# Products of the identity with itself, put into TensorE's waits at four places of a fused block kernel

## The chip, the cores and the metric

The kernel runs on the eight NeuronCores of one Trainium2 chip. Each core has a matrix engine (TensorE, PE in the rows; PEld is its weight load), VectorE (DVE), ScalarE (ACT), GpSimd (POOL), and SyncE (SP), which here issues the DMAs. TensorE's clock is granted by the chip at one of two levels, 2.4 GHz (a share of 1.00 in the rows) or 1.2 GHz (0.50). Every core runs the same program on other data, with no exchange between cores. The metric is the time on the device in microseconds of the slowest core.

## The reference, cut to what matters

```python
x = x + 0.5 * ffn(layernorm(x))        # x: 4 batches x 1024 tokens x 128
x = x + attn(layernorm(x))
x = x + 0.5 * ffn(layernorm(x))

def attn(x):                           # 16 heads of 64
    q, k, v = split(x @ qkv_w + qkv_b); q, k = rope(q), rope(k)
    a = softmax(q @ k.T / 8)
    return merge(a @ v) @ out_w + out_b

def ffn(x):                            # 64 experts, 8 of them per token, and a shared one
    s = sigmoid(x @ gate_w.T)
    # the 4 best of 8 groups of experts, in them the 8 best experts, weights normalised x 2.5
    y = sum_e w[:, e] * ((silu(x @ Wg[e]) * (x @ Wu[e])) @ Wd[e])
    return y + (silu(x @ Wsg) * (x @ Wsu)) @ Wsd
```

## The kernel before, in words

Two cores share a batch. In the first feed-forward stage (`ffn1`, `tiles` = 8, `subs` = 2) each of them computes all 1024 tokens of its batch, since attention needs keys and values of all; in attention (`attn`) and in the second feed-forward stage (`ffn2`, `tiles` = 4, `subs` = 1) it computes its own 512. Each stage is a block of its own: five hand-written programs, one for each engine, with semaphores between them, and a barrier of all engines at its end. The order on an engine is the order in which its program is written, so an instruction that waits holds all that stand behind it.

Float32 products are made from splits: x is a high part (`x_hi`, rounded) and a rest (`x_lo`), a weight likewise, and three products high x high, low x high, high x low are summed. ScalarE makes the high parts, VectorE or GpSimd the low ones.

**A feed-forward stage** begins with the layernorm on VectorE (`layernorm`, L68 to L82). TensorE then transposes the normalised x (`transposes`, L507, with the identity `ident` as the moving operand, into the banks `turn_ps`), ScalarE takes the high part (L321), VectorE the low one (L396), and TensorE computes the routing logits (L566 to L568: 64 columns wide, three products for each 128 tokens) after a wait for `gw_split`, the split of the routing weights by GpSimd (L262), which needs a DMA of this stage. ScalarE turns the logits to scores; VectorE finds the experts in some thirty small steps, of which L482 is the last. Meanwhile TensorE computes `gate(k)` and `up(k)` for the first steps k (L511 to L513, six products of 512 columns for each k). `gate(k)` waits for ScalarE to have taken step k - 2 out of its banks (L358 and L360). At k = 6 of ffn2 TensorE transposes the routing weights (L507 again, from `ffn_tmp`), and later the weighted `down` products begin.

**Attention** begins with a layernorm of the same form. TensorE transposes x (L1169), computes k and q of the first two heads (`first_project`, L1201 to L1205), the first four of sixteen pieces of v (`project_values`, L1216 to L1218), and then goes through steps g = -9, -8, ... In the steps before 0 it computes first products of q and k for the maxima (`max_scores`, L1241), each read by VectorE (L1074), and the other pieces of v, which ScalarE copies out (counted by `v_act`). When VectorE has the maxima of the first pair of heads (`neg_done`), `turn_max` transposes them (L1251), and `scores` (L1267 to L1275) with `values` (L1285) begin. `scores(g)` writes one pair of banks, `st`, so it waits for the exponential of step g - 1.

Of the kernel before, what the change touches and what calls it, by code (L numbers as in the profile page):

```python
# [19 lines left out]
P = 128  # L20
# [39 lines left out]
def layernorm(dve, nc, x, scratch, xn, stat, seq, var_ready, std_ready, xn_ready, evacuate):  # L60

    n = x.shape[1]
    var, rstd, scr = (stat[:, i, 0:n] for i in range(3))
    flat = scratch.rearrange("p n d -> p (n d)")
    parts = flat[:, 0:6 * n].rearrange("p (n s) -> p n s", s=6)
    mean_var = flat[:, 6 * n:8 * n].rearrange("p (n s) -> p n s", s=2)
    for i in range(n):
        last = nc.vector.bn_stats(parts[:, i, :], x[:, i, :])  # L68
    seq(last)
    for i in range(n):  # L70
        last = nc.vector.bn_aggr(mean_var[:, i, :], parts[:, i, :])
    seq(last)
    nc.vector.tensor_scalar(var, mean_var[:, :, 1], EPS, None, ALU.add).then_inc(var_ready, 1)

    dve.wait_ge(std_ready, 1)
    seq(nc.vector.reciprocal(rstd, scr))
    seq(nc.vector.tensor_tensor(scr, rstd, rstd, ALU.mult))
    seq(nc.vector.tensor_tensor(scr, scr, var, ALU.mult))
    seq(nc.vector.tensor_scalar(scr, scr, -0.5, 1.5, ALU.mult, ALU.add))
    seq(nc.vector.tensor_tensor(rstd, rstd, scr, ALU.mult))  # L80
    for i in range(n):
        last = nc.vector.tensor_scalar(xn[:, i, :], x[:, i, :], mean_var[:, i, 0:1], rstd[:, i:i + 1],  # L82
                                       ALU.subtract, ALU.mult)
        if i % BLOCK == BLOCK - 1:
            last.then_inc(xn_ready, 1)
    for g in range(n // BLOCK):
        evacuate(g)


def ffn_stage(nc, sem_of, name, x_sb, w_lo, ident, ident_in, dram, cw_dram, tiles, split, load_x, store_x, arena, early_loads):  # L90

    subs = tiles // BLOCK
# [5 lines left out]
    with ExitStack() as ctx:  # L98
# [6 lines left out]
        bank = [ctx.enter_context(nc.psum_tensor(f"{name}_bank{i}", [P, BANK], F32)) for i in range(8)]  # L105
# [93 lines left out]
        turn_ps, logit_ps = y_ps, cwb_ps  # L199
# [182 lines left out]
        def _(dve):  # L382
# [11 lines left out]
            def x_low(g):  # L394
                dve.wait_ge(xt_hi, g + 1)
                nc.vector.tensor_tensor(x_lo[:, cols_of(g)], turn_ps[g][:], x_hi[:, cols_of(g)].bitcast(F32),  # L396
                                        ALU.subtract).then_inc(xt_evac, 1)

            layernorm(dve, nc, x_sb[:, 0:tiles, :], scores, xn, stat, seq, var_ready, std_ready, xn_ready, x_low)
            dve.wait_ge(const_in, 48)  # L400

# [102 lines left out]
        def _(pe):  # L504
            def transposes(dst, src, g, done):
                for i in range(BLOCK):
                    last = nc.tensor.transpose(dst[g][:, i * P:(i + 1) * P], src[:, BLOCK * g + i, :], ident[:])  # L507
                last.then_inc(done, 1)
# [46 lines left out]
                              first=n == SHARED, last=n == PAIRS - 1, skip_group_check=True).then_inc(down_done, 1)  # L555

            pe.wait_ge(ident_in, 16)
            for g in range(subs):
                pe.wait_ge(xn_ready, g + 1)
                transposes(turn_ps, xn, g, xt_done)  # L560
            pe.wait_ge(gw_split, 2)
            for g in range(subs):
                pe.wait_ge(xt_evac, g + 1)
# [67 lines left out]
V_GROUPS, V_BANKS = 2 * KB, 2  # L631
# [29 lines left out]
def attention_stage(nc, sem_of, name, x_sb, arena, early_in, ident, dram, rden_dram):  # L661

    with ExitStack() as ctx:
# [3 lines left out]
        def sem(n):  # L667
            return sem_of(f"{name}_{n}")

        def ps(n, shape):  # L670
            return ctx.enter_context(nc.psum_tensor(f"{name}_{n}", shape, F32))
# [3 lines left out]
        o_ps, misc, proj, turned = ps("o_ps", [P, BANK]), ps("misc", [P, BANK]), ps("proj", [P, BANK]), ps("turned", [P, BANK])  # L675
# [45 lines left out]
        v_done, v_act = sem("v_done"), sem("v_act")  # L721
# [284 lines left out]
        def _(dve):  # L1006
# [8 lines left out]
            def x_low(g):  # L1015
                dve.wait_ge(xt_hi, g + 1)
                nc.vector.tensor_tensor(x_lo[:, half_cols(g)], max_ps[:, g, :], x_hi[:, half_cols(g)].bitcast(F32),
                                        ALU.subtract).then_inc(xt_evac, 1)

            layernorm(dve, nc, x_sb[:], tmp, xn, stat, seq, var_ready, std_ready, xn_ready, x_low)  # L1020

            def add_bias():
# [134 lines left out]
        def _(pe):  # L1157
            misc_reads = []

            def take_misc(read, count):  # L1160

                if misc_reads:
                    pe.wait_ge(*misc_reads[-1])
                misc_reads.append((read, count))

            for g in range(KH):
                pe.wait_ge(xn_ready, g + 1)
                for i in range(BLOCK):
                    last = nc.tensor.transpose(max_ps[:, g, i * P:(i + 1) * P], xn[:, BLOCK * g + i, :], ident[:])  # L1169
                last.then_inc(xt_done, 1)  # L1170
# [72 lines left out]
                last.then_inc(max_done, 1)  # L1243

            def turn_max(U):
                pe.wait_ge(neg_done, U + 1)
                if U == 0:
                    pe.wait_ge(v_act, V_GROUPS)
                take_misc(row_done, U + 1)
                for qt in range(QT):  # L1250
                    last = nc.tensor.transpose(misc[:, qt * P:(qt + 1) * P], neg[:, qt, :], ident[:])  # L1251
                last.then_inc(fin_done, 1)
# [67 lines left out]
            for g in range(FIRST, LAST):  # L1320
                if main_at(g) is not None:
                    scores(g)
                if unit_at(g, TURN_AT) is not None:
                    turn_max(unit_at(g, TURN_AT))
                if pair_at(g) is not None:
                    max_scores(*pair_at(g))
                if g == FIRST:
                    first_project(2)
                if 0 <= g - OUT_FROM < EARLY_OUT:
                    output(g - OUT_FROM)  # L1330
                if main_at(g - 1) is not None:
                    values(g - 1)
                if back_at(g, DEN_AT) is not None:
                    denominators(back_at(g, DEN_AT))
                if item_at(g) is not None:
                    project(*item_at(g))
                for v in v_at(g):
                    project_values(v)
                if g == BIAS_AT:
                    value_bias()  # L1340
                if g == KB * UNITS:
                    denominators(UNITS - 1)
# [96 lines left out]
```

## Time and profile before

| | us |
|---|---|
| median of three runs | 558.07 |
| the three runs | 513.93, 558.07, 562.59 |
| the profiled execution | 513.26 |
| its span on the slowest core (core 7) | 511.5 |
| spans of the eight cores | 507.6 to 511.5 |
| TensorE busy on core 7 | 466.8 of 511.5 |

The profiled execution took 513.26 us, of which the slowest core's span from its first to its last instruction is 511.5. Times in the rows are from the start of a core's span. The rows are of core 7 unless they say otherwise.

### The profile page before, as it was taken

The numbers are of one execution on the slowest core, as the hardware profiler recorded it, in microseconds if no ns is written. First come the engines' busy times: TensorE is split into PE (matmuls) and PEld (weight loads), VectorE is DVE, ScalarE is ACT, GpSimd is POOL, SyncE is SP. The second block draws the span as 40 slices with busy tenths as digits, with TensorE's granted clock in tenths as the row PEclk, the third lists the DMA queues.
The fourth block names the chain that finished last, engine by engine and source line by source line (L and its number), as shares of the span: only waits on it lengthen the run. The fifth ranks groups of instructions, "written<-read, shape, count | busy, mean of one in ns | idle before, by whom it ended". The sixth has DMA issues, their size and how long they took to land. (4 is left out here: it accounts for less than half of the span.)

```text
span 511.5 us, 7108 instructions; the slowest of 8 cores (507.6 to 511.5 us)
## 1 busy us (share of the span) xinstructions
PE 466.8 (91%) x2200; PEld 299.6 (59%) x2200; DVE 363.7 (71%) x611; ACT 290.5 (57%) x473; POOL 259.8 (51%) x191
## 2 busy tenths in 40 slices
PE   1998999999999389899999999999999948999995
PEld 1875688888887255454444444444445426768883
DVE  4579887777777577778788878787951274488663
ACT  2785566666665445645565646555543327877772
POOL 1448666666664312156566666555461301366663
PEclk9998999999999789799999999999999976999999
DMA  5308367777556101111121303121100108295610
GB/s 156 83 22 208 93 153 176 173 164 172 136 129 181 27 1 41 47 26 37 37 64 30 73 21 73 27 58 33 32 18 6 21 18 236 57 290 149 149 42 21
DMA packets 30645, 44.51 MB, mean 87 GB/s; under 512 B 9168, under 2 KB 20560, under 8 KB 30480
## 3 DMA queue, kind: packets, MB, share of 16 engines
q1 hardware_dynamic: 30608, 44.06, 34.5%
q8 instruction: 18, 0.29, 0.3%
q14 instruction: 19, 0.16, 0.1%
HBM read 37.83 MB, written 0.68 MB: 75 GB/s over the span
## 5 line engine op out<-in xcount | busy, mean ns | idle before, releaser
L283 POOL TENSOR_TENSOR ffn_h_lo<-ffn_h,ffn_h_hi 128x512 fp32r<-128x512 f32 x62 | 80.6, 1300 | 59.5 <-ACT ffn_h_hi L344 59.5
L951 ACT ACTIVATE arena<-attn_st 128x1024 f32<-128x1024 f32 x64 | 65.6, 1025 | 60.0 <-PE attn_st L1275 58.5
L1074 DVE TENSOR_REDUCE attn_mx<-attn_max 128x2 f32<-128x1024 f32 x60 | 73.2, 1219 | 34.4 <-PE attn_max L1241 34.3
L511 PE MATMUL ffn_bank<-ffn_x_hi,ffn_w_hi 128*128 128x512 f32 x192 | 76.6, 399 | 0.0
L512 PE MATMUL ffn_bank<-ffn_x_hi,w_lo 128*128 128x512 f32 x192 | 76.3, 397 | 0.0
L513 PE MATMUL ffn_bank<-ffn_x_lo,ffn_w_hi 128*128 128x512 f32 x192 | 75.3, 392 | 0.0
L428 DVE TENSOR_TENSOR ffn_sgc<-ffn_bank,ffn_cw_wide 128x512 f32<-128x512 f32 x72 | 49.7, 691 | 31.8 <-ACT ffn_bank L370 30.2
L370 ACT ACTIVATE ffn_bank<-ffn_bank 128x512 f32<-128x512 f32 x72 | 41.9, 582 | 49.6 <-PE ffn_bank L513 49.3
L1285 PE MATMUL attn_o_ps<-arena,attn_vp 128*64 128x512 f32 x256 | 69.6, 622 | 0.1
L344 ACT ACTIVATE ffn_h_hi<-ffn_h 128x512 fp32r<-128x512 f32 x96 | 60.1, 626 | 16.8 <-DVE ffn_h L431 11.1
L869 POOL TENSOR_TENSOR arena<-arena 128x1024 f32<-128x1024 f32 x22 | 58.3, 2652 | 11.0 <-ACT arena L951 10.6
L431 DVE TENSOR_TENSOR ffn_h<-ffn_sgc,ffn_bank 128x512 f32<-128x512 f32 x80 | 55.0, 687 | 2.7
L511 PE MATMUL ffn_bank<-ffn_h_hi,ffn_w_hi 128*128 128x512 f32 x96 | 39.3, 409 | 4.5 <-POOL ffn_h_lo L283 3.5
L513 PEld LDWEIGHTS ffn_bank<-ffn_x_lo,ffn_w_hi 128*128 128x128 f32 x192 | 36.7, 191 | 8.7
L866 POOL TENSOR_TENSOR arena<-arena 128x1024 f32<-128x1024 f32 x8 | 19.1, 2384 | 44.5 <-PE attn_misc L1297 39.3
L511 PEld LDWEIGHTS ffn_bank<-ffn_x_hi,ffn_w_hi 128*128 128x128 f32 x192 | 36.3, 189 | 8.7 <-issue 0.4
L858 POOL TENSOR_TENSOR arena<-arena 128x512 f32<-128x512 f32 x21 | 30.7, 1464 | 20.0 <-DMA arena<-arena 19.9
L512 PEld LDWEIGHTS ffn_bank<-ffn_x_hi,w_lo 128*128 128x128 f32 x192 | 36.2, 189 | 7.8
L270 POOL TENSOR_TENSOR w_lo<-ffn_raw,ffn_w_hi 128x384 fp32r<-128x384 f32 x32 | 33.2, 1044 | 11.3 <-ACT ffn_w_hi L314 11.3
L512 PE MATMUL ffn_bank<-ffn_h_hi,w_lo 128*128 128x512 f32 x96 | 38.5, 401 | 0.0
L277 POOL TENSOR_TENSOR arena<-arena 128x512 f32<-128x512 f32 x19 | 25.7, 1369 | 24.8 <-ACT arena L358 13.7
L513 PE MATMUL ffn_bank<-ffn_h_lo,ffn_w_hi 128*128 128x512 f32 x96 | 38.0, 396 | 0.0
(225 smaller groups left out, 843.1 us busy)
## 6 DMA issues: line engine op xcount, KB each, us to landing
ffn_cw_wide<-routing SPq DMA_DIRECT2D x72, 256.0 KB, 4.4
ffn_raw<-in_w_pairs SPq DMA_DIRECT2D x64, 192.0 KB, 6.4
arena<-arena SPq DMA_DIRECT2D x84, 64.0 KB, 2.0
attn_rden<-softmax_sums SPq DMA_DIRECT2D x14, 128.0 KB, 3.2
arena<-in_rope SPq DMA_DIRECT2D x1, 1024.0 KB, 8.3
attn_w_raw<-in_w_kq SPq DMA_DIRECT2D x7, 128.0 KB, 2.4
x_sb<-in_x SPq DMA_DIRECT2D x2, 256.0 KB, 3.7
arena<-in_w_v SPq DMA_DIRECT2D x1, 512.0 KB, 9.0
```

The lines of the kernel that those rows point to most:

```text
L283: nc.gpsimd.tensor_tensor(h_lo[:, i % H_RING, :], h[:, i % H_RING, :], h_hi[:, i % H_RING, :].bitcast(F32), ALU.subtract).then_inc(lo_done, 1)
L344: nc.scalar.activation(h_hi[:, i % H_RING, :], src, ACT.Copy).then_inc(hi_done, 1)
L370: nc.scalar.activation(dst, gate_ps[k % 2][:], ACT.Silu).then_inc(silu_done, 1)
L428: nc.vector.tensor_tensor(sgc[:, b, :], silu, factor, ALU.mult).then_inc(t_done, 1)
L431: nc.vector.tensor_tensor(h[:, i % H_RING, :], sgc[:, b, :], up_ps[b][:], ALU.mult).then_inc(h_done, 1)
L511: nc.tensor.matmul(out, hi, mov_hi, start=first, stop=False, **kw)
L512: nc.tensor.matmul(out, lo, mov_hi, start=False, stop=False, **kw)
L513: return nc.tensor.matmul(out, hi, mov_lo, start=False, stop=last, **kw)
L869: nc.gpsimd.tensor_tensor(acc_p[:], acc_p[:], slot(U, kb), ALU.add).then_inc(sum_pool, 1)
L951: nc.scalar.activation(p[:, g % RING, :, :], st[:], ACT.Exp, scale=HD ** -0.5).then_inc(exp_done, 1)
L1074: nc.vector.tensor_reduce(mx[:, qt, :, kh], max_out(U, n)[:], AX.X, ALU.max).then_inc(max_read, 1)
L1285: last = nc.tensor.matmul(o_ps[i * HD:(i + 1) * HD, :], vp[:, kb, at:at + HD], p[:, g % RING, i, :], start=(kb == 0), stop=(kb == KB - 1))
```

## The change

A function `keep_busy` issues n matmuls of the identity (float32, 128 x 128) by itself into the first 128 columns of a bank that is free then. It waits for nothing of its own. It is called at four places of TensorE's program: 8 products (ffn1) and 17 products (ffn2) ahead of the first transposes; 0 (ffn1) and 8 (ffn2) between the transposes and the logits; 22 at attention's begin, ahead of its first transposes; and 7 ahead of `turn_max(0)`, where they follow a new wait, for the copy of the fifteenth piece of v, since they write `o_ps`, the bank from which that copy reads. No other engine's program changes, and no result is read from what the products write.

```diff
+WARM_FIRST, WARM_LOGITS, WARM_ATTENTION, WARM_SCORES = (17, 8), (8, 0), 22, 7
+
+def keep_busy(nc, bank, ident, n):
+    for _ in range(n):
+        nc.tensor.matmul(bank[:, 0:P], ident[:], ident[:], start=True, stop=True)
...
             pe.wait_ge(ident_in, 16)
+            keep_busy(nc, turn_ps[0], ident, WARM_FIRST[subs - 1])
             for g in range(subs):
                 pe.wait_ge(xn_ready, g + 1)
                 transposes(turn_ps, xn, g, xt_done)
+            keep_busy(nc, logit_ps[0], ident, WARM_LOGITS[subs - 1])
             pe.wait_ge(gw_split, 2)
...
+            keep_busy(nc, misc, ident, WARM_ATTENTION)
             for g in range(KH):
                 pe.wait_ge(xn_ready, g + 1)
...
             def turn_max(U):
+                if U == 0:
+                    pe.wait_ge(v_act, V_GROUPS - 1)
+                    keep_busy(nc, o_ps, ident, WARM_SCORES)
                 pe.wait_ge(neg_done, U + 1)
```

TensorE's order where attention begins, before (the names are the bank written, the stationary and the moving operand; in brackets the semaphores waited for):

```order
L600 MATMUL ffn_bank<-ident,ffn_y_t 128x128 x3
L98 UNCONDITIONAL_BRANCH
L1156 UNCONDITIONAL_BRANCH [waits barrier_Pool_Activation_PE_DVE_SP_release]
L1169 MATMUL attn_max<-ident,attn_o_t 128x128 [waits attn_xn_ready]
L1169 MATMUL attn_max<-ident,attn_o_t 128x128 x3
```

and at the same place of the changed kernel, whose line numbers are some ten higher:

```order
L611 MATMUL ffn_bank<-ident,ffn_y_t 128x128 x3
L107 UNCONDITIONAL_BRANCH
L1167 UNCONDITIONAL_BRANCH [waits barrier_Pool_Activation_PE_DVE_SP_release]
L96 MATMUL attn_misc<-ident 128x128 x22
L1181 MATMUL attn_max<-ident,attn_o_t 128x128 [waits attn_xn_ready]
L1181 MATMUL attn_max<-ident,attn_o_t 128x128 x3
```

Twenty-two products (L96) now stand between the barrier and the transposes. TensorE's order ahead of the first scores, in the changed kernel:

```order
L1230 MATMUL attn_misc<-attn_k_lo,attn_x_hi 128x512
L96 MATMUL attn_o_ps<-ident 128x128 [waits attn_v_act]
L96 MATMUL attn_o_ps<-ident 128x128 x6
L1266 MATMUL attn_misc<-ident,attn_neg 128x128 [waits attn_v_act,attn_neg_done]
L1266 MATMUL attn_misc<-ident,attn_neg 128x128 x3
```

Before, L1251 (now L1266) stood right behind L1218 (now L1230). TensorE's order at the begin of ffn2, in the changed kernel:

```order
L512 UNCONDITIONAL_BRANCH [waits barrier_Pool_Activation_PE_DVE_SP_release]
L96 MATMUL ffn_bank<-ident 128x128 [waits ident_in]
L96 MATMUL ffn_bank<-ident 128x128 x16
L516 MATMUL ffn_bank<-ident,arena 128x128 [waits ffn2_xn_ready]
L516 MATMUL ffn_bank<-ident,arena 128x128 x3
L96 MATMUL ffn_bank<-ident 128x128 x8
L577 MATMUL ffn_bank<-ffn_gw_hi,ffn_x_hi 128x64 [waits ffn2_xt_evac,ffn2_gw_split]
```

Before, the four transposes (L507) followed the barrier and the logits (L566) followed them; now 17 and 8 products stand ahead of each.

## Rows read from the trace of the kernel before

**Rows 1.** The page: busy times, and the granted clock in 40 slices

```profile
PE 466.8 (91%) x2200; PEld 299.6 (59%) x2200; DVE 363.7 (71%) x611; ACT 290.5 (57%) x473; POOL 259.8 (51%) x191
...
PEclk9998999999999789799999999999999976999999
```

**Rows 2.** The cores: span, and mean granted clock

```profile
core 1: 507.6 us, clock 0.973
core 7: 511.5 us, clock 0.962
```

**Rows 3.** Stretches of core 7: length, busy times, granted clock, DMA share, GB/s

```profile
172.70:182.90 10.20, 5.73 (x17) 4.53 (x18) 7.20 (x31) 5.39 (x8) 4.90 (x6) 0.50 0.15 36
...
210.20:217.00 6.80, 6.73 (x25) 3.00 (x21) 4.92 (x5) 3.92 (x6) 1.27 (x1) 0.50 0.17 43
...
415.00:432.10 17.10, 9.32 (x30) 7.49 (x31) 9.24 (x39) 9.68 (x15) 2.00 (x4) 0.50 0.65 172
```

**Rows 4.** The same for stretches of core 1

```profile
172.90:179.80 6.90, 3.23 (x11) 2.60 (x12) 5.24 (x25) 3.23 (x6) 3.26 (x3) 0.51 0.25 45
...
207.10:210.50 3.40, 3.40 (x16) 2.22 (x15) 2.14 (x3) 1.61 (x3) 1.27 (x1) 0.50 0.29 77
```

**Rows 5.** Timeline (start, length): DMA issues as stages open, core 7

```profile
1.79 0.50 SPq L210 DMA_DIRECT2D ident<-in_ident  x1
...
171.91 0.33 SPq L794 DMA_DIRECT2D attn_qk_bias<-in_qk_bias  x1
...
417.83 0.35 SPq L211 DMA_DIRECT2D ffn_gate_w<-in_gate_w  x1
```

**Rows 6.** The tile ident: its DMA's time to landing

```profile
DMA to landing us min/median/max: 3.9/3.9/3.9
```

**Rows 7.** Timeline of TensorE, core 7, outputs of attention: two records a product

```profile
411.96 0.39 PE L1311 MATMUL attn_proj<-arena,attn_o_t 128*128 128x128 f32 x2
412.18 0.39 PE L1311 MATMUL attn_turned<-arena,attn_o_t 128*128 128x128 f32 x2
```

**Rows 8.** Timeline of TensorE, core 7, begin of attention

```profile
177.17 2.14 PE L1169 MATMUL attn_max<-ident,attn_o_t 128*128 128x128 f32 x8 [6.29 <-DVE attn_o_t L82]
...
188.13 0.50 PE L1241 MATMUL attn_max<-attn_k_hi,attn_q_hi 64*128 64x512 f32 x2 [1.17 <-ACT attn_k_hi L929]
```

**Rows 9.** Timeline of TensorE, core 7, around the first and second maxima

```profile
208.69 0.66 PE L1251 MATMUL attn_misc<-ident,attn_neg 128*128 128x128 f32 x4 [1.95 <-DVE attn_neg L1083]
...
235.28 0.66 PE L1251 MATMUL attn_misc<-ident,attn_neg 128*128 128x128 f32 x4
```

**Rows 10.** Timeline of TensorE, core 1, the same places

```profile
176.57 2.14 PE L1169 MATMUL attn_max<-ident,attn_o_t 128*128 128x128 f32 x8 [6.29 <-DVE attn_o_t L82]
...
206.93 1.03 PE L1251 MATMUL attn_misc<-ident,attn_neg 128*128 128x128 f32 x4 [1.96 <-DVE attn_neg L1083]
...
231.78 0.66 PE L1251 MATMUL attn_misc<-ident,attn_neg 128*128 128x128 f32 x4
```

**Rows 11.** Timeline of TensorE, core 7, begins of ffn1 and ffn2

```profile
10.46 2.05 PE L507 MATMUL ffn_bank<-ident,arena 128*128 128x128 f32 x8 [10.46 <-DVE arena L82]
...
421.90 1.09 PE L507 MATMUL ffn_bank<-ident,arena 128*128 128x128 f32 x4 [4.66 <-DVE arena L82]
425.46 0.42 PE L566 MATMUL ffn_bank<-ffn_gw_hi,ffn_x_hi 128*128 128x64 f32 x1 [2.47 <-POOL ffn_gw_lo L262]
...
428.05 0.77 PE L511 MATMUL ffn_bank<-ffn_x_hi,ffn_sh_hi 128*128 128x512 f32 x1
...
438.36 0.60 PE L507 MATMUL ffn_bank<-ident,ffn_tmp 128*128 128x128 f32 x4
```

**Rows 12.** Timeline of the other engines in ffn2, core 7

```profile
423.66 0.69 DVE L396 TENSOR_TENSOR ffn_x_lo<-ffn_bank,ffn_x_hi 128x512 fp32r<-128x512 f32 x1 [1.90 <-ACT ffn_x_hi L321]
...
431.20 0.60 ACT L358 ACTIVATE arena<-ffn_bank 128x512 f32<-128x512 f32 x1
...
437.25 0.69 DVE L482 TENSOR_TENSOR ffn_tmp<-ffn_pick,ffn_wsum 128x512 f32<-128x512 f32 x1
```

## The prediction

> **What bounds the kernel now.** The first view is the page. TensorE is busy for 91% of the span and the next engine, VectorE, for 71%, and the line of the granted clock stands at nine or more tenths in most of its 40 slices of 12.8 us, but dips in slice 4, which no part of the change touches, and around slices 14, 17 and 33, 34, which are the begin of attention, its first scores and the begin of ffn2 [rows 1]. So the kernel is bound by TensorE nearly everywhere, and a stretch at half clock is bought in full wherever TensorE doesn't wait in it. The second view is the list of cores: the metric is the slowest one, core 7, 511.5 us, and core 1 with a mean clock higher by 0.011 ends 3.9 us sooner [rows 2]. The program is the same on both, so that difference is the price of the clock alone, and it is the best evidence here. The third view is the clock by stretches. On core 7 it stands at 0.50 from 172.7 to 182.9, from 210.2 to 217.0 and from 415.0 to 432.1 [rows 3]; on core 1 only from 172.9 to 179.8 and from 207.1 to 210.5 in the first two places [rows 4]. Each fall comes after TensorE idled at a stage's begin or before the first maxima, and these are the places of the change.
>
> **The price of one product.** The stages' first DMA issues show when the engines pass the barrier: 171.9 for attention and 417.8 for ffn2; the identity is issued at 1.8 in ffn1 [rows 5] and lands 3.9 later, at 5.7 [rows 6]. No product of the identity with itself is in the trace. The nearest rows are float32 products of the same 128 x 128 x 128, two records each: one follows the other by 412.18 - 411.96 = 0.22 us at full clock [rows 7], so I take 0.22 at full and 0.44 at half clock.
>
> **Attention's begin.** TensorE waits 6.29 us for VectorE's normalised x, until 177.17 [rows 8]. The 22 products fill 22 x 0.22 = 4.8 us from 171.9, to 176.7, if the clock stays at 1.00; it was still 1.00 then and fell at 172.7 [rows 3]. They delay nothing, with 0.5 us to spare. What is gained is the half clock from 177.17 to 182.9, 5.7 us. It can't all come back. Core 1 had half clock only from its first transpose at 176.57 to 179.8, 3.2 us [rows 4, 10], 2.5 us less than core 7. From first transpose to first maxima it took 206.93 - 176.57 = 30.4 us, and core 7 took 208.69 - 177.17 = 31.5 [rows 9, 10]. So 2.5 us of half clock cost 1.2, just their half. The other 3.2 us would give up to 1.6 more, but VectorE makes x in two halves there, and it, not TensorE, ends the wait for the second. I take 0.7. Sum 1.9 us for core 7, 0.7 for core 1. The bounds are 0 and 2.8, half of 5.7. The wait of 1.17 for ScalarE at 188.13 [rows 8] stays, since it is the same chain shifted.
>
> **Ahead of the first scores.** TensorE waits 1.95 us for the negated maxima [rows 9]. The 7 products take 7 x 0.22 = 1.5 of it. The new wait is for a copy by ScalarE of a piece of v; behind it stand only `turn_max(0)` and what waits for that anyway, so I cost it at nothing, up to 0.5 us if ScalarE is late. The gain is read from the same two cores again: from first to second maxima core 7 took 235.28 - 208.69 = 26.6 us with 6.8 us of half clock, core 1 took 231.78 - 206.93 = 24.9 with 3.4 [rows 3, 4, 9, 10]. 3.4 us of half clock cost 1.7, again their half. The last 3.4 us could give another 1.7. But between `scores(0)` and `scores(1)` there is nothing to fill the wait for ScalarE's exponential, so a fast TensorE waits there; I take 1.0. Sum 2.7 us for core 7, 1.0 for core 1, with bounds of 1.7 and 3.4 on core 7.
>
> **ffn2.** The stage opens at 417.8 with the clock at 0.50 since 415.0. Transposes start at 421.90, logits at 425.46 after a wait for GpSimd, and the large products at 428.05 [rows 11]. Seventeen products need 17 x 0.44 = 7.5 us at half clock and don't fit into the 4.1 us until 421.90. In attention's begin the clock came back 5.7 us after the first transpose on core 7 and 3.2 on core 1, in ffn2 4.0 us after 428.05. With 4.0 it is back at 421.8, with 9 products done, and the other 8 take 1.8: the transposes start at 423.6, 1.7 us late. They take 0.55 instead of 1.09 and end at 424.15, 1.15 late. From their end at 423.0 to the end of the low half (423.66 + 0.69 = 424.35 [rows 12]) it took 1.35, so the logits can start at 425.5. The 8 products behind the transposes run to 424.15 + 1.8 = 425.9, and the logits start 0.45 late. These take 428.05 - 425.46 = 2.6 us at half clock; at full clock 1.3, to 427.2, 0.85 early. The large products after them run at full clock, but `gate(2)` needs ScalarE's first copies, which begin at 431.20 and hang on the scores, so they move by 0.85 too; VectorE's chain to L482, at 437.25 with a length of 0.69, hangs on the scores likewise and would end at 437.1. The transposes of the weights stood at 438.36 and stand at 437.1 then: 1.2 us early. Behind them the work is as before. On cores where the logits waited for the low half rather than for GpSimd the delay is 1.2 or so instead of 0.45, and 0.5 is gained. I take 1.1 on core 7, between -0.5 and 2.6.
>
> **ffn1.** 8 x 0.44 = 3.5 us from 5.7 end at 9.2, before the first transpose at 10.46 [rows 11]. The clock may be up for the transposes, but the 24 narrow products of the logits behind them may lose it again. I take 0.3, between 0 and 1.3.
>
> **The sum.** Core 7: 0.3 + 1.9 + 2.7 + 1.1 = 6.0, from 511.5 to 505.5. Core 1: 0.3 + 0.7 + 1.0 + 0.7 = 2.7, from 507.6 to 504.9. The cores come together, since what told them apart was the clock. The slowest of eight should lie a little above, and one of them may lose the clock somewhere new (half of 3.4 is 1.7 us), so I add 0.7: 506.2. What lies around the span is 513.26 - 511.5 = 1.8, so **508.0 us**, 5.3 less than the profiled execution, 1.0%. That execution stands beside the lowest of the three runs (513.93). The median, 558.07, is 45 us above a trace in which I find nothing of that size, so the forecast is for executions like the profiled one.
>
> **The rule of the notes that speaks against it.** After eight transposes, which are products with the identity, from 176.57 on and little over a microsecond of large products, core 1 had its full clock back at 179.8 [rows 4, 10]; the transposes must have helped. The Trainium skill, "TensorE: Matmul & The Clock Gate", Part 4 (PE-mode transpose), says that the full clock doesn't engage for transposes, as they don't count as busy in the same way. By that rule core 1 should have stayed at half clock longer, so the trace disagrees. If it held for plain products with the identity too, the sum would be that of the first rival below.
>
> **Rival 1: the products don't count as work for the clock.** Narrow work doesn't bring it back: through the logits from 425.46 to 428.05 TensorE was dense, and the clock stayed at 0.50 until 432.1 [rows 3, 11]. If the identity products were of that kind, the clock would fall at 172.7 all the same, after 4 of the 22; the other 18 take 18 x 0.44 = 7.9 us, to 180.6, 3.4 us past x's arrival, of which 0.2 come back since the second half of x is there by then. In ffn2 17 x 0.44 = 7.5 end at 425.3, and the transposes and 8 products (3.5) at 429.7, 4.2 us after the logits' start. Nothing is gained: 513.3 + 3.2 + 4.2 = 520.7, **slower** by 1.4%. It decides from the place where the products outlast the wait. Against it: they are 128 columns wide like the transposes. Chance 0.09.
>
> **Rival 2: the clock falls elsewhere, or the side engines bind.** Once TensorE is quicker, its waits grow, as that of 1.17 us at 188.13 and the one of about the same size that `project` has for VectorE after it. If the clock falls there for 3.4 us on some core, 1.7 are lost; and if the scores' exponentials take up the whole second half of the gain, another 1.0. That gives 510.7. Chance 0.25, for 509.8 to 513.5, which holds no change too.
>
> **Rival 3: all the half clock comes back.** Half of 5.7, 6.8 and 10.2 (421.90 to 432.1) is 11.4 us: 501.9. Against it: the side engines' chains above. Chance 0.11 for 501.5 to 505.
>
> **How the numbers follow.** My forecast, 505 to 509.8, has 0.55. The range leaves out the lowest part of rival 3 and rival 1, and is 504 to 513. Two per cent is 10.3 us, about what a measurement of this kernel can tell from no change. Below 503.0 lies part of rival 3 and a mistake of mine in the same sense: 0.08. Above 523.5 lies only a rival 1 in which more is lost: 0.02.
>
> **What would show it right or wrong.** Right: the clock at 1.00 from 171.9 to the second maxima, 30 us or less from the first transpose to the first maxima and near 24 from first to second on all cores; in ffn2 the first transposes later than before relative to the stage's begin, the weights' transposes earlier by about a microsecond; spans of the cores within some 2 us. Wrong: a clock at 0.50 while the products run, or transposes that start after x has long been ready in attention. A new fall between 185 and 195 would be rival 2.

## The result, and the profile after

The changed kernel took 509.97 us in the median of five runs (509.05 to 510.92), the kernel before 515.31 in the median of its five: 513.93, 514.94, 515.31, and 558.07 and 562.59. Some executions of any kernel here fall into a second, slower state, in which cores of one die show a lower clock; these last two are such and are left out of every ratio. The ratio is 0.9927, with a 95% interval from 0.9905 to 0.9948, clear of 1: 3.8 us less. (The means of the three and of the five runs alone, 514.7 and 510.0, give 0.991, near the lower end of it.) The forecast was 508.0, with a range from 504 to 513. The profiled execution took 509.97, of which the slowest core's span is 508.2, so 1.8 lie around it, as before.

The page of the changed kernel, of its slowest core, 3 (busy times; the granted clock in 40 slices), answers to [rows 1], and the list of cores to [rows 2]:

```profile
PE 475.7 (94%) x2324; PEld 311.4 (61%) x2324; DVE 364.7 (72%) x611; ACT 290.2 (57%) x473; POOL 263.3 (52%) x191
...
PEclk9998999999999999999999999999999988999999
```

```profile
core 3: 508.2 us, clock 0.988
core 4: 501.6 us, clock 0.990
...
core 7: 506.4 us, clock 0.985
```

The dips in slices 14 and 17 are gone; that in 33 and 34 is shallower but there. Core 7 is 5.1 us shorter, and it is no longer the slowest: core 3 is. The spans now lie 6.6 us apart (501.6 to 508.2), where they lay 3.9 apart. The clock by stretches (length, busy times, granted clock, DMA share, GB/s) of core 7 and of core 3, against [rows 3]:

```profile
172.20:177.40 5.20, 5.15 (x44) 4.96 (x44) 4.68 (x27) 3.14 (x5) 2.53 (x7) 1.00 0.27 46
204.60:206.40 1.80, 1.74 (x15) 1.53 (x13) 1.80 (x3) 1.22 (x3) 0.00 (x0) 1.00 0.15 36
412.60:416.00 3.40, 3.27 (x15) 3.30 (x16) 2.76 (x16) 2.97 (x4) 0.00 (x0) 0.50 0.18 39
13.20:23.50 10.30, 10.13 (x38) 8.89 (x38) 4.64 (x10) 6.67 (x13) 4.84 (x5) 0.50 0.21 57
```

```profile
427.70:431.10 3.40, 3.23 (x8) 2.58 (x9) 3.16 (x18) 1.90 (x5) 0.00 (x0) 0.51 0.43 156
```

The first two stretches are the new products in attention: 1.00, on all eight cores. In ffn2 half clock ends at 416.0, 3.3 us after the stage opens; before it lasted until 14 us after. On cores 1, 2 and 5 it ends 5.2 to 6.1 us after the opening. The last row is a fall that the kernel before did not have, on the core that is now the slowest. In ffn1 core 7 has half clock from 13.2 to 23.5, through the logits, with the eight products too.

TensorE's timeline on core 7 (start, length; idle time before and its releaser in brackets), answering to [rows 8, 9, 11]:

```profile
172.20 5.15 PE L96 MATMUL attn_misc<-ident 128*128 128x128 f32 x44 [1.06 <-PEq L107]
177.45 0.66 PE L1181 MATMUL attn_max<-ident,attn_o_t 128*128 128x128 f32 x4
...
186.19 0.49 PE L1253 MATMUL attn_max<-attn_k_hi,attn_q_hi 64*128 64x512 f32 x2 [1.17 <-ACT attn_k_hi L940]
...
204.61 1.72 PE L96 MATMUL attn_o_ps<-ident 128*128 128x128 f32 x14
206.73 0.66 PE L1266 MATMUL attn_misc<-ident,attn_neg 128*128 128x128 f32 x4 [0.39 <-DVE attn_neg L1094]
...
229.97 0.66 PE L1266 MATMUL attn_misc<-ident,attn_neg 128*128 128x128 f32 x4
...
412.73 5.60 PE L96 MATMUL ffn_bank<-ident 128*128 128x128 f32 x34 [0.63 <-PEq L674]
418.16 0.60 PE L516 MATMUL ffn_bank<-ident,arena 128*128 128x128 f32 x4
...
420.31 0.28 PE L577 MATMUL ffn_bank<-ffn_gw_hi,ffn_x_hi 128*128 128x64 f32 x1
...
427.56 0.48 PE L520 MATMUL ffn_bank<-ffn_x_hi,ffn_w_hi 128*128 128x512 f32 x1 [2.88 <-ACT arena L369]
...
433.24 0.60 PE L516 MATMUL ffn_bank<-ident,ffn_tmp 128*128 128x128 f32 x4
```

In attention the products end at 172.20 + 5.15 = 177.35, and the transposes start at 177.45. From first transpose to first maxima it is 206.73 - 177.45 = 29.3 us (31.5 before), and from there to the second 23.2 (26.6 before). In ffn2 the transposes start 418.16 - 412.69 = 5.5 us after the stage's opening, not 4.1, and the weights' transposes stand 433.24 - 412.69 = 20.55 after it, where they stood 438.36 - 417.83 = 20.53: **nothing gained**. The other engines in ffn2 on core 7 (SyncE's opening issue, GpSimd, ScalarE, VectorE) say why, against [rows 12]:

```profile
412.69 0.35 SPq L220 DMA_DIRECT2D ffn_gate_w<-in_gate_w  x1
```

```profile
419.13 0.24 POOL L269 CAST ffn_gw_hi<-ffn_gate_w 128x64 fp32r<-128x64 f32 x1 [22.14 <-DMA ffn_sh_raw<-in_w_shared]
```

```profile
421.98 0.36 ACT L338 ACTIVATE ffn_scores<-ffn_bank 128x256 f32<-128x256 f32 x1
422.77 0.53 ACT L323 ACTIVATE ffn_w_hi<-ffn_raw 128x384 fp32r<-128x384 f32 x1 [0.43 <-DMA ffn_raw<-in_w_pairs]
423.84 1.18 ACT L323 ACTIVATE ffn_w_hi<-ffn_raw 128x384 fp32r<-128x384 f32 x2 [0.54 <-DMA ffn_raw<-in_w_pairs]
425.04 1.28 ACT L367 ACT_TABLE_LOAD   x1
426.33 0.60 ACT L367 ACTIVATE arena<-ffn_bank 128x512 f32<-128x512 f32 x1
```

and ScalarE at the same place of the kernel before:

```profile
428.27 0.38 ACT L329 ACTIVATE ffn_scores<-ffn_bank 128x256 f32<-128x256 f32 x1 [1.01 <-PE ffn_bank L568]
428.55 1.34 ACT L314 ACTIVATE ffn_w_hi<-ffn_raw 128x384 fp32r<-128x384 f32 x3
429.90 1.28 ACT L358 ACT_TABLE_LOAD   x1
```

VectorE's last step, in the changed kernel:

```profile
430.93 0.69 DVE L491 TENSOR_TENSOR ffn_tmp<-ffn_pick,ffn_wsum 128x512 f32<-128x512 f32 x1
```

The scores come 9.3 us after the opening (10.4 before), and VectorE's chain ends at 431.62, 18.9 after it (20.1 before): 1.2 us sooner, as forecast. But ScalarE's first copy starts 13.6 after the opening (13.4 before). Between the scores and that copy stand three splits of weights and the loading of a function table (1.28 us) in both kernels; before, the three splits ran without a wait, and now they wait for their transfers twice (0.43 and 0.54). TensorE waits 2.88 us for the copies, and the queue behind brings the weights' transposes 1.6 us after VectorE is done.

Core 3 goes the same way, and there the clock falls at 427.7, behind TensorE's wait for the same copies:

```profile
427.87 0.76 PE L520 MATMUL ffn_bank<-ffn_x_hi,ffn_w_hi 128*128 128x512 f32 x1 [2.29 <-ACT arena L369]
```

Cores 1, 2 and 5 lose the gain in another place. Their clock is back 5.2 to 6.1 us after the opening, so the 17 products outlast the wait by more: the transposes start 6.4 to 6.8 after the opening, VectorE's chain ends 19.8 to 20.2 after it, and the weights' transposes follow within 0.2 us.

### The profile page after: what moved, and what is told of

Same layout as the page of the kernel before. It is cut to its first block and busy times, and to the rows that moved or that the text cites. A ratio compares the mean times of both kernels' runs of the same rounds, so it can differ in the third digit from the quotient of the medians.

```text
span 508.2 us, 7354 instructions; the slowest of 8 cores (501.6 to 508.2 us)
## 1 busy us (share of the span) xinstructions
PE 475.7 (94%) x2324; PEld 311.4 (61%) x2324; DVE 364.7 (72%) x611; ACT 290.2 (57%) x473; POOL 263.3 (52%) x191
## 5 line engine op out<-in xcount | busy, mean ns | idle before, releaser
L1085 DVE TENSOR_REDUCE attn_mx<-attn_max 128x2 f32<-128x1024 f32 x60 | 73.1, 1219 | 31.9 <-PE attn_max L1253 31.8
L437 DVE TENSOR_TENSOR ffn_sgc<-ffn_bank,ffn_cw_wide 128x512 f32<-128x512 f32 x72 | 49.7, 690 | 31.8 <-ACT ffn_bank L379 30.2
L869 POOL TENSOR_TENSOR arena<-arena 128x512 f32<-128x512 f32 x21 | 33.2, 1583 | 23.0 <-DMA arena<-arena 22.9
L286 POOL TENSOR_TENSOR arena<-arena 128x512 f32<-128x512 f32 x19 | 26.2, 1396 | 24.5 <-DVE ffn_tmp L491 24.5
```

Of the source, the lines that this page charges most:

```text
L437: nc.vector.tensor_tensor(sgc[:, b, :], silu, factor, ALU.mult).then_inc(t_done, 1)
L1085: nc.vector.tensor_reduce(mx[:, qt, :, kh], max_out(U, n)[:], AX.X, ALU.max).then_inc(max_read, 1)
```

## The experiments

Each was run in five rounds beside the kernel before. The table has, from each profiled execution, the range over the eight cores of four stretches: from attention's first transposes to the first maxima (A), from there to the third maxima (B), from attention's last output to the span's end (C), and from that output to ffn2's first transposes (T), in us, worked out from the starts of those instructions.

| kernel | ratio to before, 95% | A | B | C | T |
|---|---|---|---|---|---|
| before | 1 | 30.4 to 31.6 | 49.0 to 50.9 | 93.4 to 95.6 | 5.0 |
| changed | 0.9927 (0.9905, 0.9948) | 29.3 | 47.6 to 48.1 | 92.9 to 95.5 | 6.2 to 7.7 |
| attention_begin | 0.9935 (0.9913, 0.9956) | 29.3 | 49.0 | 93.4 to 95.0 | 5.1 |
| first_scores | 0.9967 (0.9950, 0.9983) | 30.3 to 31.8 | 48.3 | 93.6 to 96.6 | 5.0 |
| ffn2_only | 1.0014 (0.9994, 1.0035) | 30.4 to 31.5 | 49.0 | 93.6 to 96.5 | 6.9 to 7.5 |
| attention_both | 0.9928 (0.9901, 0.9956) | 29.3 | 48.1 to 48.6 | 93.5 to 94.9 | 5.0 |
| ffn1_and_attention | 0.9919 (0.9896, 0.9943) | 29.3 to 30.1 | 47.5 to 48.0 | 93.4 to 95.3 | 5.0 |
| nine_and_three | 0.9931 (0.9903, 0.9958) | 29.3 | 48.1 to 48.7 | 91.7 to 94.9 | 4.9 |
| tail_products | 0.9936 (0.9914, 0.9958) | 29.3 | 48.3 to 48.6 | 91.9 to 94.7 | 5.2 |
| tail_and_gate | 0.9961 (0.9943, 0.9979) | 29.3 | 48.3 to 48.7 | 92.2 to 95.7 | 5.2 |
| tail_and_splits | 0.9942 (0.9923, 0.9961) | 29.3 | 48.1 to 48.8 | 91.8 to 96.1 | 5.2 |
| narrow_22 | 1.0003 (0.9987, 1.0019) | 29.3 to 31.5 | 48.1 to 48.7 | 93.5 to 95.9 | 5.0 |
| narrow_products | 1.0188 (1.0153, 1.0222) | 29.3 to 31.0 | 48.1 to 48.3 | 93.4 to 95.7 | 5.0 |
| own_wait_for_gate | see below | 29.3 to 30.2 | 47.6 to 48.2 | 91.9 to 94.5 | 5.2 |

**One place at a time.** The first four change only the constants:

```diff
-WARM_FIRST, WARM_LOGITS, WARM_ATTENTION, WARM_SCORES = (17, 8), (8, 0), 22, 7
+# attention_begin:  (0, 0), (0, 0), 22, 0      first_scores:   (0, 0), (0, 0), 0, 7
+# ffn2_only:        (17, 0), (8, 0), 0, 0      attention_both: (0, 0), (0, 0), 22, 7
```

> Only the 22 products at attention's begin are left (the wait for the fifteenth piece of v stays, with no products behind it). Theory A, that the changed kernel's gain is made in attention alone, and by each place for itself: from attention's first transposes to its first maxima 29.3 us on every core (before 30.3 to 31.6), the rest as before, so about 1.8 us on the slowest core, 513.2 where the kernel before has 515. Theory B, that the two places in attention pay only together because the side engines take back what one alone gives: no more than 0.5 us faster. The new wait alone should cost nothing in both.

> Only the 7 products ahead of the first scores are left. Theory A: from first to second maxima 23.2 us (before 24.8 to 26.6), from second to third 24.7 (before 24.2), so 1.3 to 2.9 us faster, about 512.5 beside 515. Theory B, that the clock falls behind the seven products anyway, because TensorE came to them through a stretch at half clock at attention's begin: from first to second maxima 24.8 or more on some core, and under 1 us faster.

> Only the 17 and 8 products in ffn2 are left. Theory A, that the 17 outlast the wait and put the transposes, and with them the logits, off by as much as the faster logits and large products give back: from attention's last output to the end of the span 93 to 95 us as before, so within 0.7 us of 515. Theory C, that ffn2 is worth what the prediction took for it: 1.1 us faster, 513.9.

> The 22 and 7 products of attention are left, none in the feed-forward stages. Theory A, that the gain is attention's: 5 us faster on the slowest core of before, about 510.2, no slower than the changed kernel. Theory C, that ffn1's and ffn2's products are worth what the prediction took for them (0.3 and 1.1 us): 511.5, 1.4 slower than the changed kernel.

Measured: theory A in all four, with one part missed. The begin of attention is worth 0.65%, 3.3 us, more than the 1.8 expected: A falls to 29.3, which against a mean of 30.9 in ffn2_only, whose attention is that of before, explains 1.5. What the rest is, the profiles don't show; the interval alone reaches down to 2.3. The first scores are worth 0.33%, 1.7 us. There the expected 23.2 and 24.7 us did not come: from first to second maxima it is 24.1 on every core, and from second to third 24.2 as before. The 23.2 and 24.7 belong to kernels with ffn1's products, below. The fall there lasted 3.4 us on every core of attention_begin and of ffn2_only, and 6.8 only on three cores of the profile of before: it had drawn a long one, and core 7 with it. ffn2's products are worth nothing: T grows from 5.0 to 7.2, the logits take half the time, and C is as before; on seven of eight cores the weights' transposes stand within 0.2 us behind VectorE's chain, so it is the late transposes that bind there. attention_both, 509.83 us, is at the changed kernel's ratio.

**ffn1's products** (constants (0, 8), (0, 0), 22, 7):

> The 8 products of ffn1 and those of attention (22 and 7) are left, none in ffn2. It is compared with the kernel that has attention's alone, which was at 0.993 of the kernel before. Theory A, that ffn1's products bring the clock up and the narrow products of the logits lose it again: on some cores the clock is at 1.00 from about 10 and at 0.50 from about 13 to 20, the weights' transposes stand between 31.5 and 34 us as before, a single core gains up to 2 us and the slowest none: 0.993. Theory C, that ffn1's are worth the 0.3 us of the prediction: the same within what can be measured; that they cost time, because a fall after them is bought in full: slowest core later than 508.

Measured: five of eight cores were at half clock from 12 to 14 until 21 to 24, through the logits, and on the other three it had not come up before them; one gained (first transposes of attention at 175.1 on core 1, the others 176.4 to 178.5), the slowest did not. That is theory A by its times, but only in part by its cause: on core 1 the clock fell within the logits, at 14.1, and on the other four 0.3 to 1.5 us before they began, behind waits of 1.1 to 2.0 us for the normalised x. And B is 0.6 us shorter than in attention_both; the ratios, 0.9919 and 0.9928, don't tell the two apart. B is 47.5 to 48.2 in the three kernels that have ffn1's eight products and 48.1 to 48.8 in all others with the seven ahead of the scores: about 1.0 less from first to second maxima, 0.5 more from second to third. Read on core 3, the difference starts some 17 us behind the first maxima, where GpSimd waits for a transfer in one kind and not in the other. Why eight products some 200 us earlier decide that stays open.

**What keeps ffn2 from gaining.** Fewer products, that fit into the waits (constants (9, 0), (3, 0), 22, 7); and products in attention's tail, so that the clock is up when ffn2 opens:

```diff
             def output(u):
+                if u == UNITS - 1:
+                    keep_busy(nc, st[:, 0, :], ident, 2)
...
                     if u == UNITS - 1:
+                        keep_busy(nc, st[:, 0, :], ident, TAIL[n])       # 0, 3, 3, 3
                         pe.wait_ge(norm_done, u + n + 1)
...
             for u in range(EARLY_OUT, UNITS):
                 output(u)
+            keep_busy(nc, st[:, 0, :], ident, 3)
```

> In ffn2 9 products instead of 17 ahead of the transposes and 3 instead of 8 behind them (attention's 22 and 7 as in the changed kernel, none in ffn1), so that at half clock, too, they end before the normalised x is there. Theory A, that the changed kernel loses its gain in ffn2 because its 17 products outlast the wait: transposes 4.1 us after the stage opens, logits at 6.7, and wherever the clock is back by then the weights' transposes at 18.5 to 19.3 instead of 19.3 to 20.8; from attention's last output to the end 92.5 to 93.7 (93.5 to 94.9 with none), 0.8 us faster than with attention's products alone, 0.991 of the kernel before. Theory D, that ScalarE's splits of the weights, which wait for their transfers, bind ffn2's begin whatever TensorE does: no change beside attention's products alone, 0.993.

> Products of the identity in the waits of attention's last output too (2 ahead of its first, 3 ahead of each other piece, 3 behind the last, 14 in all), then 17 and 6 in ffn2, 22 and 7 in attention, none in ffn1. Theory A, that ffn2's begin is bound by a clock that has fallen already when the stage opens: no fall at 410 to 413, the 17 products end within 3.8 us, transposes 4.1 us after the opening, logits at 6.7 and the large products at 8.0, the weights' transposes at 18.0 to 18.5; from last output to the end about 92 us, 2 us faster than with attention's products alone, 0.989 of the kernel before. Theory D, that ScalarE's splits of the weights bind: weights' transposes at 19.3 or later all the same, and under 0.7 us gained. If the products in the tail delay its outputs, the tail itself is longer.

Measured: with nine and three products the transposes start 4.0 us after the opening on every core, so the overrun is gone, but the whole is no faster than with attention's alone. One core (3) shows what theory A asked for: no new fall, weights' transposes at 17.7, C = 91.7. The other seven fall to half clock again between 421 and 431. With the tail's products the clock is at 1.00 through the opening on all cores, and again one core (2) reaches 17.6 and 91.9 while the other seven fall between 422 and 431; the whole, 0.9936, is no faster either, where 0.989 was expected. TensorE on core 0 of tail_products, and the clock by stretches there (lines are two to seven higher than in the changed kernel):

```profile
413.20 4.03 PE L98 MATMUL ffn_bank<-ident 128*128 128x128 f32 x34 [0.30 <-PEq L676]
417.14 0.66 PE L518 MATMUL ffn_bank<-ident,arena 128*128 128x128 f32 x4
...
426.35 0.47 PE L522 MATMUL ffn_bank<-ffn_x_hi,ffn_w_hi 128*128 128x512 f32 x1 [2.68 <-ACT arena L371]
...
433.56 0.60 PE L518 MATMUL ffn_bank<-ident,ffn_tmp 128*128 128x128 f32 x4
```

```profile
427.20:430.60 3.40, 3.40 (x10) 2.66 (x9) 3.06 (x16) 1.79 (x3) 0.02 (x1) 0.50 0.23 85
412.00:420.00 8.00, 7.54 (x65) 7.12 (x64) 4.63 (x22) 5.14 (x7) 2.00 (x4) 1.00 0.54 139
```

A TensorE that runs ahead waits for ScalarE's copies, 2.68 us here, and the clock falls behind that wait: the fall at the opening is traded for one fourteen microseconds after it. On cores 1, 3 and 4 the logits themselves were late (6.8 to 8.3 us after the opening, 6.1 on the others), and the fall came ahead of the copies. Two kernels went after that wait, one by filling it, one by having ScalarE split three pairs of weights ahead of its first copies and not five:

```diff
+                if k == 2 and subs == 1:
+                    keep_busy(nc, y_ps[0], ident, WARM_GATE)       # 8; 4 in tail_and_splits
                 gate(k)
...
-SPLIT_EARLY = (5, 5)
+SPLIT_EARLY = (3, 5)                                               # not in tail_and_gate
```

> As the kernel with products in attention's tail (14 there, 17 and 6 in ffn2, 22 and 7 in attention), and 8 more ahead of the third step's gate product of ffn2, where TensorE waits 1.6 to 2.9 us for ScalarE's first copies and where the clock fell at 422 to 427 on six cores. Theory A, that the new fall there ate the gain of the tail: clock at 1.00 on nearly all cores from the second maxima to the end, the weights' transposes 17.6 to 18.5 us after the stage opens (before that 19.8 to 20.4 on most), 91 to 92 us from last output to end, 0.990 of the kernel before or less. Theory D, that it was ScalarE's splits that bind, not the clock: weights' transposes at 18.5 to 19.5, some 0.7 us gained.

> As the one before but with 4 instead of 8 products ahead of the third gate product, and with ScalarE splitting only three pairs of weights ahead of its first copies in ffn2, not five, so that the copies start some 0.8 us earlier and wait for fewer transfers. Theory A with D, that the wait for ScalarE's copies is made of these splits: first copies 9.8 to 10.9 us after the opening (10.7 to 12 with five splits), weights' transposes at 17.5, where VectorE's chain ends (17.4), on all cores, also on those whose transfers are late; 90.7 us from last output to end, 0.988 of the kernel before. Theory G, that the splits only move: ScalarE is late with a later copy or split by the same amount and the weights' transposes stay at 18 or more.

Measured: half of it. On four cores of each no fall is left, with the weights' transposes 17.5 to 18.8 us after the opening, and C is as low as 91.8. But the metric is the slowest core. The other four fall between 421 and 429, now behind the wait ahead of the logits, which start up to 8.5 us after the opening, and their C goes up to 95.7 and 96.1 (95.4 and 95.3 on the slowest cores). At 0.9961 and 0.9942 neither kernel is faster than attention_both. TensorE there, on core 5 of tail_and_splits, and how long the transfers of two tiles took (the two stages' least, median and most), the shared expert's weights first, the routing weights second:

```profile
423.55 0.30 PE L579 MATMUL ffn_bank<-ffn_gw_hi,ffn_x_hi 128*128 128x64 f32 x1 [2.48 <-POOL ffn_gw_lo L273]
```

```profile
DMA to landing us min/median/max: 6.6/6.7/6.8
```

```profile
DMA to landing us min/median/max: 1.7/2.9/4.1
```

GpSimd's split of the routing weights waits for one semaphore that counts three transfers, the shared expert's weights among them; the routing weights alone had long landed. The last kernel gave them a count of their own (it also issues the shared weights' transfer ahead of that of a bias, and changes the numbers of products):

```diff
-            sp.dma_start(gate_w[:], dram["gate_w"]).then_inc(const_in, 16)
+            own = subs == 1
+            sp.dma_start(gate_w[:], dram["gate_w"]).then_inc(ident_in if own else const_in, 16)
...
-            pool.wait_ge(const_in, 48)
+            if subs == 1:
+                pool.wait_ge(ident_in, 32)
+            else:
+                pool.wait_ge(const_in, 48)
...
-WARM_FIRST, WARM_LOGITS, WARM_ATTENTION, WARM_SCORES = (17, 0), (6, 0), 22, 7
-WARM_GATE = 4
+WARM_FIRST, WARM_LOGITS, WARM_ATTENTION, WARM_SCORES = (17, 8), (6, 0), 22, 7
+WARM_GATE, WARM_SHARED = 2, 3
```

> As the kernel with products in attention's tail and three early splits, and in ffn2 GpSimd splits the routing weights as soon as their own transfer has landed (1.7 to 4.1 us after its issue), where before it waits for the shared expert's weights too (6.7 us); 3 of the products stand ahead of the first gate product and 2 ahead of the third. ffn1 has its 8 products again. Theory H, that on the slowest cores the logits, and with them the scores, the choice of experts and ScalarE's first copies, hang on the transfer of weights that the logits don't need: logits 6.2 us after the opening on every core (6.2 to 8.5 before), VectorE's chain ends at 17.4 on every core, weights' transposes at 17.5 to 18.3, no fall of the clock between the opening and 440, 90.7 to 91.5 us from last output to end on all cores; slowest core 504 or less, and 0.985 of the kernel before, faster than the changed kernel. Theory D, that the shared expert's weights then hold up the first gate product by as much: weights' transposes still at 19.5 to 21 on the slowest cores, a fall in the wait ahead of the first gate product, and 0.993 as before.

Measured: 508.47 us (508.15 to 509.45). Only two runs of the kernel before can be set beside it, 512.2 and 514.7, too few for an interval; against their mean it is 0.990, where theory H had 0.985. The logits start 6.2 to 6.3 us after the opening on every core and no core falls after attention begins until 499, as theory H had it; five cores reach C = 91.9 to 92.9. Three don't, 94.3 to 94.5, and they hold the slowest core at 506.7, where 504 or less was expected. Theory D's wait is there too, as the first large products start 8.2 us or more after the opening (7.5 in the best cores of tail_products), but on four cores the weights' transposes come at 17.5 all the same. ScalarE on core 3, then on core 7, whose span is 502.2:

```profile
421.48 1.49 ACT L343 ACTIVATE ffn_select<-ffn_twice 128x1536 fp32r<-128x1536 f32 x1 [2.76 <-DMA ffn_twice<-in_twice]
422.87 0.92 ACT L334 ACTIVATE ffn_w_hi<-ffn_raw 128x384 fp32r<-128x384 f32 x2
423.69 0.36 ACT L349 ACTIVATE ffn_scores<-ffn_bank 128x256 f32<-128x256 f32 x1
```

```profile
416.67 1.48 ACT L343 ACTIVATE ffn_select<-ffn_twice 128x1536 fp32r<-128x1536 f32 x1
418.04 0.93 ACT L334 ACTIVATE ffn_w_hi<-ffn_raw 128x384 fp32r<-128x384 f32 x2
419.18 0.39 ACT L349 ACTIVATE ffn_scores<-ffn_bank 128x256 f32<-128x256 f32 x1 [0.21 <-PE ffn_bank L590]
```

Another constant's transfer stands ahead of the scores on ScalarE, and on core 3 ScalarE waits 2.76 us for it, until 8 us after the opening (cores 0 and 1 wait 1.39 and 2.22). Once more the wait is for a transfer that the step behind it doesn't need. It is the lowest median of all kernels here, but that it beats the changed kernel (509.97, beside other runs of before) is not shown.

**Which products hold the clock.** At attention's begin products of 64 columns in place of those of 128, 44 of them, then 22:

```diff
-            keep_busy(nc, misc, ident, WARM_ATTENTION)
+            for _ in range(2 * WARM_ATTENTION):            # narrow_22: range(WARM_ATTENTION)
+                nc.tensor.matmul(misc[:, 0:P // 2], ident[:], ident[:, 0:P // 2], start=True, stop=True)
```

> At attention's begin 44 products of 64 columns take the place of 22 of 128; ahead of the first scores the 7 of 128 stay; none in the feed-forward stages. The engine is filled for about the same time. Theory E, that what holds the clock is that the engine has work, whatever its width: clock at 1.00 through attention's begin, first transposes to first maxima 29.3 us, and 0.993 of the kernel before. Theory F, that products of 64 columns don't count enough, as in the logits of ffn1: clock at 0.50 from about 173 to 180 or 183, and since the remaining products then take twice as long, the transposes start late too: first transposes to first maxima 30 us or more, 0.996 or worse.

> At attention's begin 22 products of 64 columns, the same number as the 22 of 128 that they replace, since one of 64 took as long as one of 128 (0.22 us at full clock); ahead of the first scores 7 of 128; none in the feed-forward stages. Theory F, that products of 64 columns don't count enough for the clock: clock at 0.50 from 172 to 175 on, on nearly all cores, as with none; they then take 9 us instead of 4.8 and the first transposes start 3 to 5 us late; about 1.00 of the kernel before. Theory E, that any work holds the clock: as with attention's products of 128, 0.993.

Measured, TensorE on core 6 and on core 7 of narrow_products, and the clock by stretches on core 7:

```profile
171.41 10.01 PE L1178 MATMUL attn_misc<-ident 128*128 128x64 f32 x88 [1.06 <-PEq L107]
```

```profile
171.84 16.87 PE L1178 MATMUL attn_misc<-ident 128*128 128x64 f32 x88 [1.06 <-PEq L107]
```

```profile
174.50:188.00 13.50, 13.50 (x65) 13.50 (x65) 3.09 (x14) 1.16 (x2) 2.40 (x2) 0.50 0.07 16
```

I had expected one of 64 columns to take half the time; on core 6, at full clock, it takes 10.01 / 44 = 0.23 us, and one of 128 took 5.15 / 22 = 0.23. So the 44 outlast the wait and the first transposes come at 181.3 to 190.0: slower by 1.9%. On core 7 TensorE is busy for all of 13.5 us, and the clock stays at 0.50. Seven of eight cores fell at 172 to 174. With 22, four fell and four did not; the four that did not have A = 29.3, the others start 1.9 to 2.8 us late, and the whole is where the kernel before is. With the 22 products of 128 columns the clock fell here on no core of any kernel. What theory F had for the time is what came, but not on every core. The seven of 128 columns ahead of the scores do their work in both (B).

## Why the prediction was right, and where not

**The price of a product** was right: 22 in 5.15 us at full clock, the end of the last included, where 22 x 0.22 = 4.8 was forecast for their starts.

**Attention's begin**: 1.9 us on core 7, measured 31.5 - 29.3 = 2.2. The products ended 0.1 us before the transposes could start, and the wait of 1.17 us for ScalarE stayed, as said. **First scores**: 2.7, measured 26.6 - 23.2 = 3.4, of which 0.5 is given back before the third maxima (24.7 from second to third, 24.2 before). Together 5.1 where 4.6 was forecast. Part of the 3.4 isn't the seven products' doing: by themselves (first_scores) they bring 26.6 - 24.1 = 2.5 and nothing is given back, so the rest, 0.4 net, comes with ffn1's products. And 6.8 us of half clock stood there on three cores of one profile only; against the 3.4 us of the other profiles the seven are worth 1.7 us (first_scores), not 2.7. That no later fall comes up between 185 and 195 was right too. Plain products with the identity held the clock at 1.00 on every core, so rival 1 is refuted for those of 128 columns. The rule that was weighed beside it, of the Trainium skill, "TensorE: Matmul & The Clock Gate", Part 4 (PE-mode transpose), speaks of transposes. With 22 products of 64 columns the clock fell on four of eight cores, the transposes came 1.9 to 2.8 us late there (rival 1 had 3.4), and the gain was gone.

**ffn2** is the term that was mis-sized: 1.1 forecast, 0.0 on core 7, and ffn2_only shows none for the kernel (1.0014). The steps up to VectorE's chain came as written: transposes 5.5 after the opening (5.8 forecast), logits 7.6 (8.1), large products 9.0 (9.4), end of the chain 18.9 (19.3). The step that failed is the one that lets `gate(2)` move with the scores. It hangs on ScalarE's first copies, and between the scores and these ScalarE has three splits of weights, which wait for transfers that no product hurries: the copies came 13.6 us after the opening, not 12.5, and the weights' transposes 20.55 after it, not 19.3. That this wait can then bring the clock down was named for attention (rival 2: the clock falls elsewhere), not for here; it came on core 3 at 427.7. On cores 1, 2 and 5 an earlier step failed: the clock was taken to be back 4.0 us after the opening and the transposes to be 1.7 us late, and they were 2.3 to 2.7 late with the clock back after 5.2 to 6.1. Taking that overrun away (nine_and_three) or the fall at the opening (tail_products) did not make the whole faster, so no one step alone holds ffn2.

**ffn1**: 0.3 forecast. On core 7 the transposes started at 12.01, not 10.46, since x came 0.8 us later and VectorE's layernorm took longer; TensorE, done with its eight products, waited 1.92 us for it. The clock came up ahead of the logits on four cores and fell again on all four, as feared, though only on three of them within the logits (on core 7 at 13.2, where its logits began at 14.17); cores 4 and 6 gained over 2 us at attention's begin, core 3 lost as much, but where attention opens also lies 1.4 to 2.3 us apart between the cores of each kernel that has no products in ffn1, so what is theirs in it can't be told from these profiles. What the eight products give is in stretch B, 0.6 us, for a reason that stays open.

**The slowest of eight**: 0.7 was added for it, 1.8 measured (508.2 against core 7's 506.4). "The cores come together" was wrong. Core 3 is 0.8 us behind core 7 when attention begins and loses another 0.9 in ffn2, where its clock falls. That the arrival of transfers now tells the cores apart is shown for ffn2 alone (own_wait_for_gate, core 3 against core 7). The total came out 2.0 us above the forecast: 1.1 from ffn2, 1.1 from here and 0.6 from ffn1 (0.3 lost on core 7, not gained), less 0.5 from attention, make 2.3; the other 0.3 came back on core 7 between the third maxima and the end, where no term stood. The range, 504 to 513, would have held the median of every kernel here with attention's 22 products of 128 columns, so it is attention's stretches that speak for the mechanism, and not the total.

## What to carry to other kernels

Filling a wait ahead of dense TensorE work with products that nobody reads is worth up to half of the half-clock time behind it, as long as the products end before the wait does at the clock that they will run at: attention's 22 fit since the clock was still up when they began, ffn2's 17 began at half clock and did not. A stage's first waits are the places to look; products in the last waits of attention kept the clock up too, but the whole gained nothing by them. Before that, see what ends the waits a little further on: a TensorE that comes sooner waits longer there and may lose the clock there. And where a metric is that of the slowest of several cores, look at whether a semaphore that counts several transfers holds a step which needs only the first of them.

## What was not expected of the hardware

A float32 product of 64 columns with a 128 x 128 stationary operand took 0.23 us at full clock, as long as one of 128. TensorE, wholly busy with these for 13.5 us, was granted half clock throughout. The transfer of the shared expert's weights (192 KB) took 6.6 and 6.8 us to land in the two stages on core 5 of tail_and_splits, and that of the routing weights, issued 0.9 us ahead of it, 1.7 and 4.1.
